# Turning the last head's queries and keys on TensorE, moving eight squares to ScalarE, and interleaving the last two feed-forward blocks

### What is the reference?

```python
def layernorm(x):                      # no scale, no bias
    return (x - mean(x)) / sqrt(var(x) + 1e-5)

def attention(x):                      # 16 heads of 128
    q, k, v = split(x @ w_qkv)
    q, k = rope(q), rope(k)
    q = layernorm(q) * ln_scale + ln_bias
    k = layernorm(k) * ln_scale + ln_bias
    a = tril((q @ k.T) ** 4)
    return ((a / a.sum(-1)) @ v) @ w_out

x = x + layernorm(attention(layernorm(x)))
alpha = mean(abs(w), axis=1)
x = x + layernorm(layernorm(x) @ (sign(w) * alpha).T + bias)
```

### Which lines change?

Three things are changed. Head 15's normalised queries and keys are no longer transposed by DMA: TensorE multiplies eight 128 x 128 blocks at a time by the identity into two PSUM banks, and VectorE evicts them with scale and bias, in four "turn" steps (two halves, queries and keys) in place of "final" and "gain". In head 14 the second square of units 0 to 15 is ScalarE's alone; from unit 16 on VectorE keeps the odd ones. In the second part the feed-forward step is split into banks, factors and closing step, and for row blocks 14 and 15 these parts are issued in an interleaved order, with two Y buffers in place of one.

```diff
 def squared_by_vector(h, u):
-    return u % 4 != 0 if h == H - 1 else h == H - 2 and u % 2 == 1
+    k = u % 40
+    return k % 4 != 0 if h == H - 1 else h == H - 2 and k >= 16 and k % 2 == 1
...
-                if m == (12 if p < H else 3):
+                if m == 12 and p < H:
                     yield ("final", p - 1, 0, 0)
-                if m == (15 if p < H else 8):
+                if m == 15 and p < H:
                     yield ("gain", p - 1, 0, 0)
+                if 2 <= m < 6 and p == H:
+                    yield ("turn", p - 1, (m - 2) // 2, m % 2)
...
-            Y = TB(nc.sbuf_tensor("Y", [128, E], F32))
+            Y = [TB(nc.sbuf_tensor(f"Y{i}", [128, E], F32)) for i in range(2)]
...
+        def row_parts():
+            for kind, c in row_steps():
+                if kind == "proj":
+                    yield ("proj", c, 0)
+                elif c < MC - 2:
+                    for nb in range(4):
+                        yield ("bank", c, nb)
+                    yield ("factors", c, 0)
+                    yield ("close", c, 0)
+            a, b = MC - 2, MC - 1
+            for nb in range(4):
+                yield ("bank", a, nb)
+            yield ("bank", b, 0)
+            yield ("factors", a, 0)
+            yield ("bank", b, 1)
+            yield ("bank", b, 2)
+            yield ("close", a, 0)
+            yield ("bank", b, 3)
+            yield ("factors", b, 0)
+            yield ("close", b, 0)
...
-                    w.wait_ge(qf, 2 * (h + 1))
+                    w.wait_ge(qf, 2 * (h + 1) + (2 if h == H - 1 and i >= 2 else 0))
...
+                elif kind == "turn":
+                    w.wait_ge(qn, 496 + 16 * a)
+                    w.wait_ge(vp, 256)
+                    w.wait_ge(qf, 30 + 2 * a + b)
+                    for m in range(8):
+                        o = b * N + (8 * a + m) * 128
+                        mm = t.matmul(P1[:, m * 128:(m + 1) * 128], QN[:, o:o + 128],
+                                      IDENT[:], start=True, stop=True)
+                    mm.then_inc(tq, 1)
...
+                elif kind == "turn":
+                    w.wait_ge(tq, 2 * a + bb + 1)
+                    v.tensor_scalar((QFM, KFM)[bb][par][:, a * 1024:(a + 1) * 1024],
+                                    P1[:, 0:1024], GAM[:], BET[:], AOT.mult,
+                                    AOT.add).then_inc(qf, 1)
...
-            for kind, c in row_steps():
+            for kind, c, nb in row_parts():
...
+                elif kind == "bank":
+                    cm, y = CM[c % 2], Y[c % 2]
...
-                        w.wait_ge(fin, c)
+                    w.wait_ge(fin, c - 1)
```

More of the change, by code:

```diff
@@ L297, in build_nc @@
         qst, hst, hsd, qn, qf = sem("qst"), sem("hst"), sem("hsd"), sem("qn"), sem("qf")
+        tq = sem("tq")
         ps, s2, s4, tri, pvd = sem("ps"), sem("s2"), sem("s4"), sem("tri"), sem("pvd")
@@ L331, in stage_a_over @@
             w.wait_ge(oh, 256)
-            w.wait_ge(d_qk[1], 256)
+            w.wait_ge(d_qk[1], 240)
             w.wait_ge(ala, 16)
@@ L427, in tensor_program @@
                     w.wait_ge(vp, 256)
+                    w.wait_ge(qf, 34)
                     w.wait_ge(alb, h)
@@ L659, in vector_program @@
                                     AOT.subtract, AOT.mult).then_inc(l2c, 1)
-                else:
-                    bm, cm, x = BM[c % 5], CM[c % 2], X[c % 5]
+                elif kind == "bank":
+                    cm, y = CM[c % 2], Y[c % 2]
+                    cols = slice(nb * 512, (nb + 1) * 512)
                     w.wait_ge(d_bias, 16)
-                    for nb in range(4):
-                        cols = slice(nb * 512, (nb + 1) * 512)
-                        w.wait_ge(pc, 4 * c + nb + 1)
-                        w.wait_ge(fin, c)
[L667 to L676, removed]
+                    w.wait_ge(pc, 4 * c + nb + 1)
+                    w.wait_ge(fin, c - 1)
+                    v.tensor_tensor(y[:, cols], PC[:, cols], ALPHB[:, cols],
+                                    AOT.mult).then_inc(mul, 1)
+                    w.wait_ge(mul, 4 * c + nb + 1)
+                    v.tensor_tensor(y[:, cols], y[:, cols], ACC[:, cols],
+                                    AOT.add).then_inc(yb, 1)
+                    w.wait_ge(yb, 4 * c + nb + 1)
+                    w.wait_ge(yag, c)
+                    v.bn_stats(YST[:, nb * 6:nb * 6 + 6], y[:, cols]).then_inc(yst, 1)
+                    if nb == 3:
+                        w.wait_ge(yst, 4 * (c + 1))
+                        v.bn_aggr(cm[:, 0:2], YST[:]).then_inc(yag, 1)
+                elif kind == "factors":
+                    bm, cm = BM[c % 5], CM[c % 2]
                     w.wait_ge(csd, c + 1)
@@ L685, in vector_program @@
                                     AOT.add).then_inc(cst, 1)
+                else:
+                    cm, x, y = CM[c % 2], X[c % 5], Y[c % 2]
                     for n, cols in pieces(c):
                         w.wait_ge(xsh, n + 1)
-                        v.scalar_tensor_tensor(x[:, cols], Y[:, cols], cm[:, 3:4], x[:, cols],
+                        v.scalar_tensor_tensor(x[:, cols], y[:, cols], cm[:, 3:4], x[:, cols],
                                                AOT.mult, AOT.add).then_inc(fin, 1)
```

### What does the profiler show before the change?

One profiled execution on the slowest core, in us unless ns is written; L12 is line 12 of the kernel. 1 busy time (PEld: TensorE's weight loads), 2 busy tenths in 40 slices (PEclk: granted clock), 3 DMA queues, 4 the chain that ended last, 5 costly groups with the idle time before them and its releaser, 6 DMA issues.

```text
span 1552.1 us, 31277 instructions; the slowest of 8 cores (1540.9 to 1552.1 us)
## 1 busy us (share of the span) xinstructions
PE 1406.8 (91%) x9224; PEld 808.3 (52%) x9224; DVE 1156.7 (75%) x3058; ACT 789.0 (51%) x1634; POOL 204.9 (13%) x374
## 2 busy tenths in 40 slices
PE   3668999999999999999999999847899999999995
PEld 1445656656656656566566566524444444444442
DVE  4868878778778778778777787754477777677776
ACT  3771677767767776777777677657000100101001
POOL 1000111211212212112112212211100000000000
PEclk9999999999999999999999999958999999999998
DMA  9544433624624624435345337974843233342222
GB/s 249 200 96 76 83 65 60 110 49 69 117 38 81 103 48 83 89 55 90 73 67 94 62 61 120 145 112 102 267 108 133 91 136 109 109 132 86 96 55 82
DMA packets 185892, 155.18 MB, mean 100 GB/s; under 512 B 168544, under 2 KB 168544, under 8 KB 177536
## 3 DMA queue, kind: packets, MB, share of 16 engines
q0 software_dynamic: 15840, 89.73, 25.5%
q1 hardware_dynamic: 169888, 63.45, 19.2%
HBM read 132.19 MB, written 29.36 MB: 104 GB/s over the span
## 4 chain that ended last, share of the span: by engine, by line
PE 68%; DVE 12%; issue 8%; ACT 5%; DMA 4%; SPq 1%; POOL 0%; DVEq 0%; ACTq 0%; POOLq 0%
PE P L367 32%; PE P L448 14%; PE P L462 12%; PE P L401 5%; PE P L418 5%; ACT XB L736 2%; DMA AFM<-OUTH 2%; DVE T L493 2%; DMA QN<-xb 2%; DVE T L496 1%; ACT LNXT L706 1%; DVE XB L611 1%; DVE QR L503 1%; DVE QN L576 1%; DVE QST L510 1%
## 5 line engine op out<-in xcount | busy, mean ns | idle before, releaser
L367 PE MATMUL P<-WH,LNXT 128*128 128x384 bf16 x4096 | 760.7, 327 | 52.8 <-ACT LNXT L706 25.3
L367 PEld LDWEIGHTS P<-WH,LNXT 128*128 128x128 bf16 x4096 | 395.8, 98 | 320.0 <-issue 70.5
L736 ACT ACTIVATE XB<-P 128x512 bf16<-128x512 f32 (+3 forms) x640 | 330.1, 522 | 29.0 <-PE P L401 19.0
L741 ACT ACTIVATE S4B<-XB 128x512 bf16<-128x512 bf16 (+3 forms) x375 | 217.8, 581 | 54.1 <-ACT XB L736 1.7
L401 PE MATMUL P<-QFM,KFM 128*128 128x512 bf16 (+3 forms) x640 | 226.5, 361 | 3.2 <-ACT XB L736 2.1
L448 PE MATMUL P<-LNXT,WH 128*128 128x512 bf16 x1024 | 224.8, 381 | 2.3 <-DMA WH<-attn_sc 2.3
L462 PE MATMUL P<-SW,L2F 128*128 128x512 fp8e4 x1024 | 223.3, 379 | 0.0
L493 DVE TENSOR_TENSOR T<-P,CS 128x256 f32<-128x256 f32 x256 | 107.6, 420 | 113.5 <-PE P L367 112.2
L787 POOL TENSOR_TENSOR S4B<-S4B,TRI 128x128 bf16<-128x128 bf16 x160 | 80.6, 505 | 688.2 <-ACT S4B L741 679.8
L448 PEld LDWEIGHTS P<-LNXT,WH 128*128 128x128 bf16 x1024 | 100.5, 98 | 124.2 <-issue 4.6
L462 PEld LDWEIGHTS P<-SW,L2F 128*128 128x128 bf16 x1024 | 100.2, 98 | 120.8
(11 more groups left out here) (96 smaller groups left out, 1072.8 us busy)
## 6 DMA issues: line engine op xcount, KB each, us to landing
WH<-wqkv POOLq DMA_DIRECT2D x16, 1536.0 KB, 15.5
X<-xb POOLq DMA_DIRECT2D x9, 1024.0 KB, 5.3
out<-X POOLq DMA_DIRECT2D x9, 1024.0 KB, 4.3
XB<-fwt POOLq DMA_DIRECT2D x16, 512.0 KB, 8.8
LNXT<-wout POOLq DMA_DIRECT2D x16, 512.0 KB, 12.1
attn_sc<-AFM SPq DMA_DIRECT2D x15, 512.0 KB, 4.6
XB<-xb SPq DMA_DIRECT2D x7, 1024.0 KB, 7.1
WH<-attn_sc POOLq DMA_DIRECT2D x13, 512.0 KB, 6.1
```

Of the source, the lines that this page charges most:

```text
L367: mm = t.matmul(PQ[m % 2][:, 0:384], LNXT[:, m * E + kc * 128:m * E + (kc + 1) * 128], WH[par][:, kc * 384:(kc + 1) * 384], start=(kc == 0 ...
L736: s.activation(S2B[u % 4][:, 0:nj], PS[u % 4][:, 0:nj], ACTF.Square).then_inc(s2, 1)
L741: s.activation(S4B[u % 8][:, 0:nj], S2B[u % 4][:, 0:nj], ACTF.Square).then_inc(s4, 1)
```

### What were the times without the change?

| what | value |
|---|---|
| time, median of 3 runs | 1554.66 us (1554.28 to 1642.04) |
| profiled execution: time, span of its slowest core | 1553.65 us, 1552.1 us |
| spans of the cores | 1540.9 to 1552.1 us |
| TensorE busy (matmul) | 1406.8 us, 91% |
| VectorE busy | 1156.7 us, 75% |
| ScalarE busy | 789.0 us, 51% |
| GpSimd busy | 204.9 us, 13% |
| TensorE busy, 1000 to 1020 us, granted clock | 8.91 us, 0.59 |
| TensorE busy, 1020 to 1040 us, granted clock | 8.31 us, 0.67 |
| TensorE busy, 1100 to 1160 us, granted clock | 60.00 us, 1.00 |
| TensorE busy, 1530 to 1553 us, granted clock | 6.30 us, 0.71 |

### Faster or slower?

Run time stayed within half a per cent, down by 0.35%.

The changed kernel takes 1548.54 us (median of 7 runs) against 1554.66 us, a ratio of 0.9965 with a 95% interval of 0.995 to 0.998: about 5.4 us faster (0.0035 x 1554.66). The profiled execution's slowest core is core 0 with 1546.0 us, against core 3 with 1552.1 us before; the average of the eight cores in these two executions went only from 1545.0 to 1542.2 us.

The account below looks back on a forecast made before the run. TensorE was taken to bound the kernel nearly everywhere, except in two stretches: minus 8 to 9 us in head 14 and minus 3 us at the end sum to minus 11 to 12 us, giving 1543 us, 8 times in 10 between 1535 and 1552.

Parts of the forecast that it names:

- The end: Last feed-forward blocks: interleaving fills VectorE's idle time ahead of block 14's closing step with block 15's banks, minus 3 us.
- The head-14 stretch: Head 14's attention: removing head 15's query transfers ends a TensorE wait, net minus 8 to 9 us, all on the path.
- The gap: Head 14: TensorE's 10.0 us wait for a mask, with VectorE waiting on head 15's late queries, goes away.
- What comes back in the early part: Head 14: fuller ScalarE work and TensorE's 32 extra small matmuls return about 1 to 2 us of the gain.
- The forecast's own argument for the other side: Head 14: VectorE and TensorE hold each other up in four turns, four times some 2.2 us; with the squares, about 1555 us.
- the squares on the path: Head 14, second half of the counter-argument: ScalarE's eight extra squares lie wholly on the path, 4.5 us.
- The path to the projection: After the last head: the projection follows directly, so head 14's minus 8 to 9 us lies all on the path.

### Why was the prediction wrong?

It forecast 1543 us, a gain of 11 to 12 us; the kernel took 1548.54 us, 5.4 us faster by the ratio. It was right on the sign and on the end of the kernel; on the stretch of head 14 it failed, and most of the forecast lay there.

**The end (forecast: minus 3 us): right.** From the last matmul to the end the cores took 15.9 us on average before and 13.1 us after. With the interleaving alone this was 13.0 us, and the kernel took 0.9973 of the time before (0.9959 to 0.9987).

**The head-14 stretch (forecast: minus 8 to 9 us, "all on the path, since the projection follows the last head directly"): this step failed, in its path and in its size.** The main cause of the measured outcome is that what the turns saved in head 14's stretch was given back on the way to the projection and in the projection's first matmuls, so that nearly all of the gain is the interleaving's: the whole change took 0.9965 of the time before, the interleaving alone 0.9973, with overlapping intervals. On the average of the cores of one execution each, the whole change had 2.3 us less in head 14's stretch than the interleaving alone (42.8 against 45.1 us), and 1.5 us more up to the projection and 0.9 us more in the second part. Only when the projection's first rows were loaded earlier did the turns show in the time: 0.9944 (0.993 to 0.9959) with them, 0.9979 (0.9968 to 0.9989) with the same early loads and without them. From 0.9965 to 0.9944 are about 3 us, half of what was missing; those two intervals overlap a little. The rest is the size of the stretch itself, which became shorter by 2.8 us on the average of the cores (45.6 to 42.8 us) and by 5.9 us between the slowest core before and the slowest after, not by 8 to 9 us. One by one:

- The gap. 10.0 us was the longest TensorE wait of the slowest core. On the other seven cores the same wait was 5.6 to 9.0 us (mean of all eight 7.1 us), and in the profiles of three more kernels that kept the DMA transposes, the slowest core's was 7.1 to 8.7 us: 10.0 us was a high draw. The gap did go; from head 14's 17th square to its end the cores went from 27.6 to 22.0 us on average, from 30.6 to 22.0 us between the two slowest. The kernel's time is that of the slowest core, so the slowest core was the right one to read, but once its wait is gone the other cores set the end, and they had less to win.
- What comes back in the early part (forecast: 1 to 2 us, for ScalarE's eight squares and 32 small matmuls). It was 2.9 us: first to 17th square 17.96 us before, 20.82 us after. And it was not the squares: with the squares given back to VectorE the stretch stayed at 21.0 us, with the turns undone and the squares kept on ScalarE it was 17.7 us. What cost it was the turns themselves: TensorE, in order, stood 2.3, 0.8 and 2.1 us in front of three of them for VectorE's normalising and evictions, and the batches of eight took 1.0 us each, the first two of them at a granted clock of 0.50 (1010 to 1020 us); ScalarE waited 2.5 us in this stretch for the score matmuls behind them, and not at all with the turns undone. The forecast's own argument for the other side, the two engines holding each other up in the turns, was the true one for this term, though it put four times 2.2 us on it; its other half, the squares on the path, was not true.
- The path to the projection. It does not follow the last head directly: it waits for attention rows that SyncE loads behind the last head's third transpose, and that transpose was issued behind 2 MB of residual rows. Before, that transpose landed 2.7 to 5.9 us after its issue (mean of the cores 3.8 us), after the change 3.0 to 7.6 us (mean 5.3 us); the projection began 2.7 us behind the last square on average before (2.2 to 4.5) and 3.8 us after (2.3 to 5.3). With the residual rows issued later the transpose took 2.4 us on every core that was read. The wait cost twice, since behind it the projection began at the lower clock (up to 631 in place of 379 ns a matmul): on the six cores of the changed kernel that waited longer, the second part took 442.2 to 445.1 us, five of them over 443.5, and on the two with a 2.3 us wait it took 442.2 us. The lower clock also came without a longer wait: one core before the change began 2.2 us behind the last square, ran its first 13 matmuls at the lower clock and took 444.8 us. With the rows loaded early the projection began 2.3 us behind the last square on all eight cores and the kernel took 1544.39 us.

The Trainium skill, "DMA: Bandwidth & Descriptors", section "Queues, rings and completion order", says that on each DMA engine what SyncE has put on its queue is consumed in ring order; it does not promise that it also completes in that order. By that rule a transpose has its turn only behind two 1 MB loads that SyncE put there first, and the trace agrees: on all eight cores of the changed kernel the transpose landed 0.4 to 2.0 us after the second load (on core 0 at 1083.2 and 1081.2 us), and with the loads behind it the transpose took 2.4 us.

Added up between the two slowest cores, 1552.1 to 1546.0 us: first square of head 14 at 1007.8 in place of 1006.1 us (+1.7), early stretch +2.7, late stretch -8.6, from there to the last square -1.5, to the projection +0.8, second part +1.3, tail -2.5; together -6.1 us.

Two things stay open. The first +1.7 us lies ahead of all that was changed around head 14 and at the end: in the seven profiled executions the average start of head 14 lay between 1005.2 and 1007.8 us, and no run looked for the cause. And why the residual loads took longer after the change (8.4 us to landing on the average of the cores, 7.5 us before) was not tested; the cores issue them closer together, from 1067.8 to 1071.8 us in place of 1067.4 to 1077.6 us, which would fit competition between cores. The Trainium skill, "HBM Reference", section "Specifications (TRN2)", says that two cores share one memory domain's bandwidth; no run here separates that.

### What carries over to other kernels?

Before a saved wait is booked as saved time, follow the next consumer back to all that releases it: here it was not the last head's arithmetic but a load, in line behind a transpose, in line behind 2 MB that nobody needed yet. Read a wait that comes from transfers on every core, not on the slowest alone: a fix of the slowest core is worth no more than its lead over the next one, and the longest wait of one execution (10.0 us) can be a high draw (7.1 us on the average of the cores). And a piece of work given to an idle engine that works in program order is not free: it stands until its input is there, as TensorE's turns did for 5.2 us, and all that is behind it stands too.

### What was not expected of the hardware?

A DMA transpose of four blocks that lands in 2.4 us by itself landed in 3.0 to 7.6 us behind two 1 MB loads of the same issuer, and in up to 11.1 us in the kernel with the early rows. There it no longer held up the projection, though the core with the 11.1 us was also the one that later waited 2.8 us for its first feed-forward block. Turning a 128 x 128 block on TensorE has a recorded duration of 314 ns (median), but the records overlap, and a batch of eight took 1.01 us; the granted clock was 0.50 from 1010 to 1020 us, with the engine waiting in between. Also, the eviction of 128 x 1024 with scale and bias took 1.34 us where the similar row of before had 1.23 us.
